# Feed-forward two row tiles behind attention in place of one, in a fused graph-attention and expert kernel

**Profile.** The page is one execution under the profiler, slowest core; times in us unless marked ns, Lnnn a source line. Parts: engine busy times, 40 slices in busy tenths (PEclk is TensorE's granted clock), DMA queues, the critical chain, the costliest instruction groups (busy, mean ns, idle before and its releaser), DMA issues.

```text
span 363.1 us, 7731 instructions
## 1 busy us (share of the span) xinstructions
PE 334.9 (92%) x2984; PEld 241.9 (67%) x2984; DVE 283.1 (78%) x734; ACT 202.3 (56%) x385; POOL 154.8 (43%) x143
## 2 busy tenths in 40 slices
PE   0899997299689999999999999999999999999996
PEld 0666564088349759669679579589488487597563
DVE  5836576899988968968978979779779779685564
ACT  2563887395438638538447467377287286361130
POOL 6640587058435416426336236146055055152120
PEclk9998999659999999999999999999999999999999
DMA  7931692802002003002002002002002000000000
GB/s 220 309 113 56 195 208 62 245 2 74 2 1 78 13 0 91 3 12 77 2 15 76 2 14 76 0 18 76 0 16 70 1 16 2 0 19 2 2 14 15
DMA packets 10393, 19.91 MB, mean 55 GB/s; under 512 B 1972, under 2 KB 7332, under 8 KB 10356
## 3 DMA queue, kind: packets, MB, share of 16 engines
q1 hardware_dynamic: 10356, 19.41, 18.9%
HBM read 18.01 MB, written 1.39 MB: 53 GB/s over the span
## 4 chain that ended last, share of the span: by engine, by line
PE 79%; DVE 10%; issue 3%; POOL 3%; ACT 3%; DMA 1%; SPq 0%; DVEq 0%
PE psum L1260 14%; PE psum L1296 10%; PE psum L1300 10%; PE psum L1297 10%; PE psum L1224 6%; PE psum L1219 6%; PE psum L1220 6%; PE psum L1207 3%; PE psum L1190 2%; PE psum L1162 2%; PE psum L1155 2%; DVE work L896 1%; DMA xall<-x 1%; PE psum L1277 1%; PE psum L1281 1%
## 5 line engine op out<-in xcount | busy, mean ns | idle before, releaser
L524 POOL TENSOR_TENSOR work<-work 128x992 f16<-128x992 f32 (+3 forms) x33 | 71.0, 2152 | 39.5 <-ACT work L633 39.5
L1296 PE MATMUL psum<-ew,h_hi 128*128 128x512 f16 x176 | 66.7, 379 | 3.5 <-ACT h_hi L661 2.8
L1297 PE MATMUL psum<-ew,h_hi 128*128 128x512 f16 x176 | 66.7, 379 | 0.0
L1260 PE MATMUL psum<-flat_hi,in_lo 128*128 128x124 f16 (+1 forms) x352 | 60.3, 221 | 0.0
L1260 PE MATMUL psum<-flat_lo,in_hi 128*128 128x124 f16 (+1 forms) x352 | 60.2, 221 | 0.0
L1260 PE MATMUL psum<-flat_hi,in_hi 128*128 128x124 f16 (+1 forms) x352 | 60.2, 221 | 0.0
L1219 PE MATMUL psum<-v_hi,work 128*128 128x257 f16 x242 | 54.9, 273 | 0.0
L1220 PE MATMUL psum<-v_lo,work 128*128 128x256 f16 x242 | 54.8, 273 | 0.0
L533 POOL TENSOR_TENSOR h_lo<-hid,h_hi 128x496 f16<-128x496 f32 (+1 forms) x22 | 30.4, 1380 | 35.0 <-ACT h_hi L661 35.0
L1300 PE MATMUL psum<-ew,h_lo 128*128 128x512 f16 x176 | 45.2, 379 | 0.0
L1012 DVE SCALAR_TENSOR_TENSOR acc_o<-psum,comb,acc_o 128x256 f32<-128x256 f32 x43 | 20.8, 483 | 28.8 <-PE psum L1300 28.5
(11 more groups left out here) (185 smaller groups left out, 687.4 us busy)
## 6 DMA issues: line engine op xcount, KB each, us to landing
adj_sb<-adj SPq DMA_DIRECT2D x11, 592.4 KB
stage<-ex_out SPq DMA_DIRECT2D x8, 512.0 KB, 4.8
out<-acc_o SPq DMA_DIRECT2D x11, 112.0 KB
xall<-x SPq DMA_DIRECT2D x1, 1120.0 KB
xall<-x SPq DMA_DIRECT2D x2, 512.0 KB, 5.2
stage<-sh_in SPq DMA_DIRECT2D x2, 512.0 KB, 9.7
stage<-ex_in SPq DMA_DIRECT2D x2, 512.0 KB, 10.8
adj_sb<-adj SPq DMA_DIRECT2D x10, 63.5 KB
```

Source lines behind the costliest of these rows:

```text
L524: nc.gpsimd.tensor_tensor(scored(p_lo[:, u], t, u), scored(prob[:, u % 2], t, u), scored(p_hi[:, u], t, u), ALU.subtract).then_inc(plo_don ...
L1260: ins = mm(bank[:, c * P:c * P + rows(t)], lhsT=a[:, w, k, cols], rhs=b[:, k, 0:rows(t)], start=(n == 0), stop=(n == len(terms) - 1))
L1296: mm(bank, lhsT=h_hi[:, 1, k, :], rhs=ew[:, 0, k, cols], start=(k == 0), stop=False)
L1297: mm(bank, lhsT=h_hi[:, 1, k, :], rhs=ew[:, 1, k, cols], start=False, stop=False)
```

**Old kernel.**

| | us |
|---|---|
| median of 3 runs (364.18 to 364.32) | 364.28 |
| the profiled execution | 364.94 |
| its span | 363.1 |
| TensorE (PE) busy | 334.9 (92%) |
| VectorE (DVE) busy | 283.1 (78%) |
| ScalarE (ACT) busy | 202.3 (56%) |
| GpSimd (POOL) busy | 154.8 (43%) |
| one repeating step (tiles 2 to 9) | 26.15 |
| mean exponential of a unit (L628) | 0.95 |
| mean rounding of a unit (L633) | 0.96 |
| mean low half of a unit (L524) | 2.15 |

**Computes.**

```python
def gnn(inp, adj, W, a, wtrans):
    h = inp @ W
    e = leaky_relu(h @ a[:F] + (h @ a[F:]).T, 0.2)
    att = softmax(where(adj > 0, e, -1e12), axis=1)
    neg = -softmax(where(adj > 0, -e, -1e12), axis=1)
    return elu(concatenate([att @ inp, neg @ inp], axis=1) @ wtrans)

def ffn(x):
    flat = layernorm(x) * ln_scale + ln_bias
    out = swiglu(flat @ shared_in_w.T) @ shared_out_w.T + shared_out_b
    # top group of 2, softmax over its 4 experts, two kept: comb, cnt (rows x 8)
    h = swiglu(flat @ expert_in_w.T)
    out = out + cnt @ expert_out_bias
    for e in range(8):
        out = out + comb[:, e:e+1] * (h @ expert_out_weight[e].T)
    return out

x = x + gnn(layernorm(x), adj, ...)
x = x + ffn(layernorm(x))
```

**Patch.** The feed-forward in `tile(t)` becomes that of tile t - 2 on all engines. x1 and y are kept twice and picked by t % 2. A new `first_tile` does attention of tile 1 alone, together with the weight pieces 9 and 11 that the first step held; a new `ffn_alone` does the feed-forward of tile 9 alone, ahead of `last_tile`. Stores follow the loads of the adjacency by four tiles in place of three.

```diff
--- before.py
+++ after.py
@@ -129,8 +129,9 @@
                       for h in range(2))
-        tail_sb = sb("tail_sb", [P, 4, C])
-        new, elu, x1, y = (tail_sb[:, n, :] for n in range(4))
+        tail_sb = sb("tail_sb", [P, 6, C])
+        new, elu = (tail_sb[:, n, :] for n in range(2))
+        x1s, ys = ([tail_sb[:, 2 + 2 * m + n, :] for n in range(2)] for m in range(2))
         bn = sb("bn", [P, 6])
...
@@ -436,10 +437,11 @@
 
-            for t in range(3, T):
+            load_adj(3)
+            for t in range(4, T):
                 load_adj(t)
-                store(t - 3)
-            for t in range(T - 3, T):
+                store(t - 4)
+            for t in range(T - 4, T):
                 store(t)
...
@@ -533,17 +535,15 @@
             def tile(t):
-                f = t - 1
+                f = t - 2
                 flat_low(f)
...
                 lows(t, 1)
-                if t == 1:
-                    weight_split(10)
+                if t == 2:
+                    weight_split(12)
                 hid_low(f, 0)
...
                 hid_low(f, 1)
-                if t == 1:
-                    weight_split(12)
                 rstd(t)
@@ -559,10 +559,16 @@
             rstd(0)
-            tile(1)
-            for t in range(2, T - 1):
+            lows(1, 0)
+            lows(1, 1)
+            weight_split(10)
+            lows(1, 2)
+            rstd(1)
+            for t in range(2, T):
                 tile(t)
-            tile(T - 1)
+            flat_low(T - 2)
+            hid_low(T - 2, 0)
+            hid_low(T - 2, 1)
             flat_low(T - 1)
...
@@ -676,18 +682,29 @@
 
+            def first_tile():
+                exps(1, 0)
+                highs(1, 0)
+                exps(1, 1)
+                highs(1, 1)
+                weight_hi(9)
+                mask(2)
+                exps(1, 2)
+                highs(1, 2)
+                act.wait_ge(rows_done, 3)
+                ramps(2)
+                mrow_copy(2)
+                elu_part(1)
+                weight_hi(11)
+
             def tile(t, more):
-                f = t - 1
+                f = t - 2
                 flat_part(f)
-                first = isinstance(t, int) and t == 1
+                first = t == 2
                 exps(t, 0)
                 highs(t, 0)
-                if first:
-                    weight_hi(9)
                 exps(t, 1)
                 highs(t, 1)
-                if first:
-                    weight_hi(11)
                 route_exp(f)
...
@@ -703,12 +720,20 @@
                 hid_high(f, 1)
-                if first:
-                    act.wait_ge(rows_done, 3)
                 if more:
...
                 elu_part(t)
+
+            def ffn_alone():
+                f = T - 2
+                flat_part(f)
+                route_exp(f)
+                tanhs(f, 0)
+                hid_high(f, 0)
+                cnt_copy(f)
+                tanhs(f, 1)
+                hid_high(f, 1)
 
...
@@ -758,10 +783,11 @@
             act.wait_ge(ln_scaled, 1)
-            tile(1, True)
+            first_tile()
             for t in range(2, T - 1):
...
             tile(T - 1, False)
+            ffn_alone()
             last_tile()
@@ -911,10 +937,12 @@
                 xt = xall[:, t, :] if isinstance(t, int) else xall[:, bass.ds(t, 1), :].rearrange("p a c -> p (a c)")
+                x1 = x1s[t % 2]
                 tails.link(nc.vector.scalar_tensor_tensor(out=x1[:, :], in0=new[:, :], scalar=0.0, in1=xt, op0=ALU.max, op1=ALU.add))
 
+                x1 = x1s[t % 2]
                 dve.wait_ge(elu_exp, t + 1)
...
@@ -927,8 +955,8 @@
                 dve.wait_ge(rstd1, t + 1)
-                after(dve, flat_tr, t)
-                nc.vector.tensor_scalar(y[:, :], x1[:, :], mv[:, 0:1], mv[:, 3:4], ALU.subtract, ALU.mult).then_inc(y_ready, 1)
+                after(dve, flat_tr, t - 1)
+                nc.vector.tensor_scalar(ys[t % 2][:, :], x1s[t % 2][:, :], mv[:, 0:1], mv[:, 3:4], ALU.subtract, ALU.mult).then_inc(y_ready, 1)
                 tails.done()
@@ -991,7 +1019,7 @@
                 after(dve, out_stored, 32 * t)
-                nc.vector.scalar_tensor_tensor(out=acc_o[:, :], in0=f_ps[3][:, 0:C], scalar=1.0 / (H_SCALE * W_SCALE), in1=x1[:, :],
+                nc.vector.scalar_tensor_tensor(out=acc_o[:, :], in0=f_ps[3][:, 0:C], scalar=1.0 / (H_SCALE * W_SCALE), in1=x1s[t % 2][:, :],
                                                op0=ALU.mult, op1=ALU.add).then_inc(so_used, 1)
@@ -999,7 +1027,7 @@
                 last = isinstance(t, int) and t == T - 1
-                so_far = x1 if last and n == 0 else acc_o
+                so_far = x1s[t % 2] if last and n == 0 else acc_o
                 if n == 0:
...
@@ -1015,24 +1043,39 @@
 
+            def prepare(t):
+                prepare_start(t)
+                prepare_max(t, 0)
+                prepare_max(t, 1)
+                prepare_shift(t)
+
+            def first_tile():
+                scores(1, 0)
+                weight_lo(8)
+                scores(1, 1)
+                scores(1, 2)
+                weight_lo(9)
+                prepare(2)
+                tail_start(1)
+                weight_lo(11)
+                tail_middle(1)
+                tail_end(1)
+
+            def third_pair(f):
+                add_pair(f, *((END_ORDER[0][2], 2) if f == T - 2 else (2,)))
+
             def tile(t, more):
-                f = t - 1
-                first = isinstance(t, int) and t == 1
+                f = t - 2
                 scores(t, 0)
-                if first:
-                    weight_lo(8)
-                else:
+                if f > 0:
                     add_pair(f - 1, 3)
...
                 swiglu(f, 0)
-                if first:
-                    weight_lo(9)
                 scores(t, 2)
                 gate_end(f)
-                if first:
-                    weight_lo(11)
+                if f == 0:
                     weight_lo(13)
...
@@ -1047,7 +1090,20 @@
                 tail_end(t)
-                add_pair(f, *((END_ORDER[0][2], 2) if t_is_end(t) else (2,)))
+                third_pair(f)
+
+            def ffn_alone():
+                f = T - 2
+                add_pair(f - 1, 3)
+                gate_start(f, logit_ps)
+                gate(f)
+                swiglu(f, 0)
+                gate_end(f)
+                swiglu(f, 1)
+                add_shared(f)
+                add_pair(f, 0)
+                add_pair(f, 1)
+                third_pair(f)
 
...
@@ -1111,11 +1167,11 @@
             tail_end(0)
-            tile(1, True)
-            for t in range(2, T - 2):
+            first_tile()
+            for t in range(2, T - 1):
                 tile(t, True)
-            tile(T - 2, True)
             tile(T - 1, False)
+            ffn_alone()
             last_tile()
@@ -1229,7 +1285,7 @@
                 for k in range(KC):
-                    ins = nc.tensor.transpose(f_ps[0][:, k * P:(k + 1) * P], y[:, k * P:(k + 1) * P], ident_f[:, :])
+                    ins = nc.tensor.transpose(f_ps[0][:, k * P:(k + 1) * P], ys[t % 2][:, k * P:(k + 1) * P], ident_f[:, :])
                 ins.then_inc(flat_tr, 1)
@@ -1300,9 +1356,18 @@
 
+            def first_tile():
+                shifts(1, 0)
+                shifts(1, 1)
+                attend(1, 0)
+                shifts(1, 2)
+                attend(1, 1)
+                attend(1, 2)
+                mrow_part(2)
+
             def tile(t, more):
-                f = t - 1
-                first = isinstance(t, int) and t == 1
+                f = t - 2
+                first = t == 2
                 shifts(t, 0)
...
@@ -1334,10 +1399,22 @@
                     mrow_part(t + 1)
-                if first:
                     low_done(pe, 13)
                     low_done(pe, 12)
-                expert_pair(f, END_ORDER[0][2] if t_is_end(t) else 2)
+                expert_pair(f, 2)
+
+            def ffn_alone():
+                f = T - 2
+                flat_transposes(f)
+                expert_pair(f - 1, 3)
+                gate_logits(f, logit_ps)
+                hidden(f, 0)
+                hidden(f, 1)
+                counts(f)
+                shared_out(f)
+                expert_pair(f, 0)
+                expert_pair(f, 1)
+                expert_pair(f, END_ORDER[0][2])
 
...
```

**Predicted.** TensorE was taken as the limit where tiles repeat, at 26.15 us a step, so only its waits at both ends change. 364.3 + 9.6 + 1.3 = 375.2, taken as 374.8 us for some overlap; range 369.5 to 378.5.

**Outcome.** The kernel now needs 4.6% more time.

| | before | changed |
|---|---|---|
| median time, us | 364.32 | 381.10 |
| ratio, 95% interval | | 1.0459 [1.0445, 1.0474] |
| profiled execution, us | 364.94 | 382.83 |
| its span, us | 363.1 | 381.1 |

The profiled execution of the changed kernel is the longest of its six; the others have spans of 379.0 to 379.7 us. About 1.0 us of its 18.0 us lies ahead of the steps that were changed: the scores of tile 1 start at 73.00 in place of 71.96 us.

The account below looks back on a forecast made before the run.

Parts of the forecast that it names:

- The second step: Attention of tile 2 with feed-forward 0: 22.7 us of work, 3 for the clock, 1 for GpSimd's split; tile 3 near 124.
- The direction and the place: Repeating steps: reordering wins nothing; TensorE's waits change at both ends; slower, with chance 0.95.
- The length of the lone step: Attention of tile 1 alone: a chain over VectorE, ScalarE and GpSimd, about 24.5 us from 72.8 to tile 2's scores, at 97.3.
- 3 us for the half clock: Second step: TensorE stands idle before tile 2's scores and starts again at half clock, adding 3 us.
- GpSimd's second split: Second step: GpSimd's other weight split adds 1 us.
- the step of tile 3: Taken as a repeating step of 26.15 us, filled by TensorE's work at full clock.
- The end: Feed-forward alone waits some 2 us for hidden rows; the last tile's short y wait goes; net +1.3 us.
- the last tile's wait for y: At the end: a short wait, 0.7 of the 3.3 us for y, would go.
- The longer wait for y, 2.6 us: At the start: this wait was said to be already within the 9.3 us before the change.
- the 9.3 us of waits and half clock: Kernel before, first mixed step from 72.8 to 105.6 us: 23.5 us of work, the other 9.3 us waits and half clock.
- the waits around the lone step: Attention of tile 1 alone plus the second step: waits of 18.9 us in place of 9.3, +9.6 us.

**Why it came out slower than forecast.**

The forecast was 374.8 us, with a range of 369.5 to 378.5; the changed kernel took 381.10 us, against 364.32 before. In this section the lone step is attention of tile 1 without a feed-forward beside it, from its first scores to those of tile 2. The second step is attention of tile 2 with the feed-forward of tile 0, up to the shifts of tile 3. A weight piece is a part of the large weights that is being split in these first steps.

**The direction and the place were right.** The forecast was that nothing can be won in the repeating steps and that TensorE waits more at both ends. From 156 us on, a step of the changed kernel is 26.15 us with 26.15 us of matmuls, as before. With the second copies of x1 and y alone, and the lag of one tile kept, the kernel took 364.53 us against 364.55.

**The main cause.** Running attention two tiles ahead makes one step in which attention has no feed-forward beside it. That step is a chain: shifts, scores on VectorE, exponential and rounding on ScalarE, low half on GpSimd, three units of it with one set of score banks in PSUM, then the mask's maxima, then the tail, and only then the next scores. In the changed kernel it takes 25.4 us for 8.8 us of TensorE's work. With the lone step moved to tile 2, where no weight is being split, it still took 20.05 us, and the kernel 379.04 us: 14.5 of the 16.8 us. Of that, 12.2 us are the lone step and the one behind it, and 2.3 us the lone feed-forward at the end. Both exist only because of the longer lag.

**The length of the lone step came out right, in part by luck.** It was forecast as 25.3 us from scores to scores (71.96 to 97.3) and measured as 25.4. The forecast gives only the sum of its chain. Yet the two maxima for the next mask, 1.56 us each where nothing disturbs them, took 3.49 and 2.83 us, 3.2 us more, and the forecast names no such stretching. The lines of VectorE and of GpSimd in the changed kernel, each from the timeline:

```profile
84.35 3.49 DVE L895 CUSTOM_DVE_ANT_0 ttr_out<-madj,t_row 128x1354 bf16<-128x1354 bf16 x1
...
87.89 2.83 DVE L895 CUSTOM_DVE_ANT_0 ttr_out<-madj,t_row 128x1354 bf16<-128x1354 bf16 x1
```

```profile
83.27 3.14 POOL L521 TENSOR_TENSOR ew<-stage,ew 128x1024 f16<-128x1024 f32 x1
86.37 2.92 POOL L526 TENSOR_TENSOR work<-work 128x744 f16<-128x744 f32 x1
```

GpSimd's operations end at 86.41 and 89.29 us, VectorE's 1.43 us later each, at 87.84 and 90.72. That is close to the 1.56 us of an undisturbed maximum, so each seems to have run only when GpSimd had let go.

**The second step was mis-sized by 3 us.** It was forecast as 26.7 us from scores to the next tile's shifts: 22.7 us of work, 3 us for the half clock and 1 us for GpSimd's second split. It took 29.7 (98.43 to 128.13). TensorE is busy in 26.0 of these, about the 25.7 forecast, and the clock was as foreseen: 0.50 until 102 us and 0.70 on average to 108 us. The idle time is 3.7 us in place of 1: the last 1.4 us of a wait for VectorE's scores, and 2.3 us for the expert hidden rows. Ahead of these rows VectorE sat 1.9 us until ScalarE had weight piece 13, and its gate operations, which choose the experts, ran long beside GpSimd (1.98 us for one that takes 0.22 in an undisturbed step). No run separates these parts. What the runs do show is that single repairs here gain nothing: with the scores taken ahead of the tail the kernel took 382.01 us, with both of GpSimd's splits moved 385.48, with matmuls that feed nothing in TensorE's waits 383.46, against 381.10.

**One step was taken for undisturbed and was not: 1.7 us.** The forecast counted the step of tile 3 as 26.15 us. It took 27.88, with 26.17 us of VectorE in place of 21.87; TensorE waits 1.6 us for the expert counts. VectorE and GpSimd come into this step at other times than in a settled one, and some of its operations stand beside GpSimd's:

```profile
134.12 1.25 DVE L978 TENSOR_SCALAR z<-gl,pen 128x4 f32<-128x4 f32 x2
...
135.86 2.13 DVE L986 TENSOR_TENSOR cmp_eq<-cmp_eq,earlier 128x64 f32<-128x64 f32 x1
```

```profile
135.84 2.07 POOL L526 TENSOR_TENSOR work<-work 128x992 f16<-128x992 f32 x1 [0.63 <-ACT work L639]
```

**The end was mis-sized by 1 us, most of it a misread wait.** The forecast put 2 us of waits into the lone feed-forward and took off 0.7 us, as the last tile's wait for y. That wait is not at the end. In the kernel before, TensorE has no wait in the list behind 106 us, and the 0.7 us are those of tile 1's y:

```profile
105.63 0.44 PE L1232 MATMUL psum<-ident_f,tail_sb 128*128 128x128 f32 x2 [0.75 <-DVE tail_sb L931]
```

The last tile takes 22.8 us in both kernels, so nothing was gained there. The lone feed-forward takes 19.70 us (338.79 to 358.49) for 17.35 us of work; 1.2 us of the waits are the expert hidden rows and 0.5 the expert counts. The end as a whole has 2.3 us over the work, where 1.3 were forecast. The longer wait for y, 2.6 us, was misplaced too: it ended at 72.10 us, ahead of the 9.3 us of waits and half clock that the forecast counted from 72.8 us and said to contain it. This changed no term, since the work ahead of 72 us is the same in both kernels.

**The step that failed.** The term is the waits around the lone step, +9.6 us in the forecast and 12.7 + 1.7 measured. With the 1.0 us at the end, 3.1 + 1.7 + 1.0 = 5.8 us are missing, and with them the forecast sum of 375.2 us is 381.0.

**The half clock is a minor part.** TensorE's attention matmuls do stand in the lone step's chain at half clock, for some 5.7 us. But with 71 matmuls that feed nothing, which kept the clock at 1.00 until 90 us, that step became only 0.5 us shorter. With GpSimd's two splits moved, the same filling made it 2.3 us shorter (26.07 to 23.75). The second step then had the full clock to 116 us and became 0.2 us shorter (30.34 to 30.15), so of the 3 us that were forecast there for the clock hardly any came back: other waits took their place. On the whole kernel the filling saved 1.9 us where both splits had been moved. It cost 2.4 us where they had not, where the gate fell beside GpSimd's operations and took 9.0 us in place of 5.7. The Trainium skill, "TensorE: Matmul & The Clock Gate", Part 1, says that the gate passes either half or all of the pulses; the stretches of 0.50 and 1.00 here agree, and a value such as 0.70 is then a stretch with both in it.

**What to carry to other kernels.**

A longer lag between two stages pays for every stage that it leaves alone at the ends. Here the price of the lone attention was the length of its chain (25.4 us), not the busy time of the engine that sets the pace (8.8 us). Where the repeating step already has no idle time on that engine (26.15 of 26.15 us here), the longer lag has nothing to win in it. Before a helper's work is moved into its idle time, look at what the engine it contends with does there. With GpSimd's two splits moved into its idle time the kernel took 385.48 us in place of 381.10, since VectorE was on the critical chain there. And a wait that is taken off a sum should be looked up by its time: a list of waits says how long, not where.

**What the runs showed of the hardware.**

In these traces a VectorE operation with two inputs in SBUF is held while a GpSimd operation runs that began first, until it ends. The mask's maximum, 1.56 us in an undisturbed step, took up to 3.49 us; an operation on 64 elements a row took 0.22 us or 2.13 us, ten times as long. Some with one tensor input are held as well: the pair that forms z took 1.25 us beside GpSimd in tile 3's step, and 0.45 us where the tail was moved and GpSimd stood beside it only for its first 0.3 us. It goes both ways: the low half of the third unit on GpSimd took 1.60 us in the second step and 2.92 us beside the maxima. The Trainium skill, "SBUF — State Buffer", section "Who interferes with whom", states that a VectorE instruction with two SBUF inputs contends with a GpSimd instruction that reads SBUF; the times at which the two maxima end, 1.43 us behind GpSimd's each, agree. In sizing a chain such operations are to be taken at what stands beside them, not at their mean on the page. These stretches also do not vanish with a local repair. With the splits moved, another small operation for the mask took 2.18 us, and with TensorE's waits filled, four of the gate's took 1.08 to 2.18 us where each takes 0.22.
